# Second residual of two chunks on VectorE, ScalarE's splits and norms in other slots, first loads on another queue

### What does this kernel compute?

```python
x = layernorm(x + linear_attn(x))          # cumulative: num = Q.cumsum(K V), den = Q.cumsum(K)
x = layernorm(x + cross_attn(x, ctx))      # mask keeps j % n_q == i: one key per query, else the mean
h = silu(x @ w1.T * s1) * (x @ w2.T * s2)  # the gates, 256 -> 1024
h = gelu(h @ h1.T * t1); h = gelu(h @ h2.T * t2)
x = layernorm(x + (h @ w3.T) * s3)
```

### Which lines change?

It touches five places. (1) VectorE instead of GpSimd adds the second residual of chunks 2 and 3, in slots 8 and 11 of the first gates; chunks 0 and 1 stay on GpSimd. (2) ScalarE's `hi` split of chunk 1 goes from slot 2 to slot 4 and its first norm of chunk 2 from slot 4 to slot 6; VectorE's `lo` split goes from slot 4 to slot 5. (3) GpSimd's first factors wait for the norm that read the ones before. (4) The first loads of `ctx_chunk` and `xt` are issued by SyncE behind `xT` of chunk 1, not by ScalarE. (5) The state's last update in the last chunk and the product with the zero state in the first are left out, on TensorE and VectorE.

```diff
             load_xT(1)
+            load_ctx(0)
+            load_xt(0)
             sp.wait_ge(wvo_done, 1)
 ...
             def first_factors(n, done):
+                if n:
+                    pool.wait_ge(x1_made, n)
                 factors(mv_made[0], norm_ready[0], 0, n, done)
 ...
             load_block(1)
-            second_residual(2)
             first_factors(3, 10)
 ...
             nc.gpsimd.dma_start(W_out[:, :], ffn_w[:, W3:WCOLS]).then_inc(got_W_out, 16)
-            second_residual(3)
 ...
-            act.dma_start(ctx_chunk[0][:, :, :], ctx_feat[:, :, 0:T]).then_inc(got_ctx[0], 16)
-            act.dma_start(xt[0][:, :, :], x_tok[0]).then_inc(got_xt[0], 16)
 ...
                     if s == 0:
-                        if i == 4:
-                            first_norm(CHUNKS - 2)
                         if i == 2:
                             keep_x2T(1)
+                        if i == 4:
                             split_x_hi(1)
+                        if i == 6:
+                            first_norm(CHUNKS - 2)
                         if i == 9:
                             first_norm(CHUNKS - 1)
 ...
-                for t in range(TT):
+                for t in range(TT - 1 if n == CHUNKS - 1 else TT):
                     dve.wait_ge(state_step, TT * n + t + 1)
 ...
+            def second_residual(n):
+                dve.wait_ge(x1_made, n + 1)
+                dve.wait_ge(u_copied, n + 1)
+                to = x2_all[:, n, :].rearrange("p (t d) -> p t d", d=D)
+                nc.vector.tensor_tensor(to, res1[n % 2][:, :, :], ub[n % 2][:, :, :], ALU.add).then_inc(res2_made, 1)
 ...
                         if i == 1:
                             first_moments(CHUNKS - 2)
-                        if i == 4:
+                        if i == 5:
                             split_x_lo(1)
                         if i == 6:
                             first_moments(CHUNKS - 1)
+                        if i == 8:
+                            second_residual(CHUNKS - 2)
+                        if i == 11:
+                            second_residual(CHUNKS - 1)
 ...
-                for t in range(TT):
+                for t in range(TT - 1 if n == CHUNKS - 1 else TT):
                     mm = nc.tensor.matmul(delta_ps[:, t, :], kv[:, t, 0:KH], kv[:, t, KH:2 * KH + 1], start=True, stop=True)
 ...
-                pe.wait_ge(state_step, TT * (n + 1) + 1)
+                pe.wait_ge(state_step, TT * (n + 1) + (n < CHUNKS - 1))
                 for t in range(TT):
                     cols = slice(t * P, (t + 1) * P)
-                    nc.tensor.matmul(numT_ps[:, cols], kv1[n % 2][:, t, KH:2 * KH + 1], sT[:, t, :], start=True, stop=False)
-                    mm = nc.tensor.matmul(numT_ps[:, cols], state[:, state_of(n, t), :], qT[n % 2][:, cols], start=False, stop=True)
+                    carried = n > 0 or t > 0
+                    mm = nc.tensor.matmul(numT_ps[:, cols], kv1[n % 2][:, t, KH:2 * KH + 1], sT[:, t, :], start=True,
+                                          stop=not carried)
+                    if carried:
+                        mm = nc.tensor.matmul(numT_ps[:, cols], state[:, state_of(n, t), :], qT[n % 2][:, cols], start=False,
+                                              stop=True)
```

### What does the profiler show before the change?

How to read it: one execution, slowest core, us unless ns; L and a number is a source line. 1 busy time by engine, 2 the same in 40 slices (tenths; PEclk the granted TensorE clock), 3 DMA queues, 4 the chain that set the end, 5 groups by cost and what they waited for, 6 DMA issues and landing times.

```text
span 367.7 us, 5049 instructions
## 1 busy us (share of the span) xinstructions
PE 356.0 (97%) x1772; PEld 297.1 (81%) x1772; DVE 279.7 (76%) x561; ACT 234.3 (64%) x417; POOL 69.2 (19%) x109
## 2 busy tenths in 40 slices
PE   8999999988999999999999999999999999999993
PEld 4888898867788888788889987878888888888893
DVE  4358878699999689695768559977759959666784
ACT  2144465965559867977868247557788677785812
POOL 2302463346041201000100201000010011000033
PEclk9999999999999999999999999999999999999998
DMA  7997892268787865797576114106676874970002
GB/s 230 343 253 262 271 340 87 77 208 147 199 283 253 257 201 159 213 231 224 179 227 192 60 60 144 49 3 183 194 208 176 239 230 131 275 212 2 0 30 92
DMA packets 28047, 65.47 MB, mean 178 GB/s; under 512 B 2225, under 2 KB 3186, under 8 KB 27634
## 3 DMA queue, kind: packets, MB, share of 16 engines
q0 software_dynamic: 17632, 36.70, 37.3%
q1 hardware_dynamic: 9314, 26.81, 21.2%
q10 hardware_dynamic: 1072, 1.59, 1.2%
HBM read 52.51 MB, written 8.39 MB: 166 GB/s over the span
## 4 chain that ended last, share of the span: by engine, by line
PE 87%; ACT 4%; DVE 3%; DMA 2%; issue 2%; SPq 0%; POOLq 0%; POOL 0%; DVEq 0%; ACTq 0%
PE ps L1409 55%; PE ps L1369 9%; PE ps L1430 8%; PE ps L1278 3%; DMA wout<-in_wout 2%; PE ps L1291 2%; PE ps L1336 2%; PE ps L1241 1%; PE ps L1237 1%; ACT R L670 1%; DVE R L1036 1%; ACT res L583 1%; PE ps L1261 1%; PE ps L1300 1%; PE ps L1301 1%
## 5 line engine op out<-in xcount | busy, mean ns | idle before, releaser
L1409 PE MATMUL ps<-Z_hi,a_blk 128*128 128x512 f32 x448 | 174.5, 390 | 0.7 <-issue 0.6
L1409 PE MATMUL ps<-Z_lo,a_blk 128*128 128x512 f32 x448 | 174.3, 389 | 0.0
L989 DVE TENSOR_TENSOR Z_lo<-R,Z_hi 128x512 fp32r<-128x512 f32 x128 | 81.7, 695 | 41.7 <-ACT Z_hi L648 41.7
L1409 PEld LDWEIGHTS ps<-Z_hi,a_blk 128*128 128x128 f32 x448 | 84.1, 188 | 19.3 <-issue 1.8
L1409 PEld LDWEIGHTS ps<-Z_lo,a_blk 128*128 128x128 f32 x448 | 84.1, 188 | 17.4
L648 ACT CAST Z_hi<-R 128x512 fp32r<-128x512 f32 x128 | 70.4, 622 | 6.7 <-DVE R L1036 6.7
L701 ACT ACTIVATE R<-ps,scales 128x512 f32<-128x512 f32 x48 | 30.8, 687 | 13.9 <-PE ps L1409 13.9
L512 POOL DMA_DIRECT2D a_blk<-weight_sums x16 | 14.1, 881 | 114.9 <-PE ps L1409 114.7
L1036 DVE SCALAR_TENSOR_TENSOR R<-ps,scales,R 128x512 f32<-128x512 f32 x32 | 23.7, 745 | 10.3 <-ACT R L670 10.2
L1430 PE MATMUL ps<-W_out,Z_hi 128*128 128x256 f32 x128 | 30.9, 284 | 0.0
L1430 PE MATMUL ps<-W_out,Z_lo 128*128 128x256 f32 x128 | 30.8, 283 | 0.0
(11 more groups left out here) (115 smaller groups left out, 478.4 us busy)
## 6 DMA issues: line engine op xcount, KB each, us to landing
a_blk<-weight_sums POOLq DMA_DIRECT2D x16, 1024.0 KB, 5.6
a_blk<-in_ffn_w POOLq DMA_DIRECT2D x12, 1024.0 KB, 5.9
w_orig<-in_ffn_w SPq DMA_DIRECT2D x32, 352.0 KB, 3.3
prep<-in_ffn_w POOLq DMA_DIRECT2D x8, 512.0 KB, 8.4
weight_sums<-prep SPq DMA_DIRECT2D x2, 2048.0 KB, 8.8
W<-in_ffn_w POOLq DMA_DIRECT2D x1, 2048.0 KB, 9.0
x2T_kept_rows<-x2T_all SPq DMA_DIRECT2D x4, 512.0 KB, 2.6
xT<-in_x_feat SPq DMA_DIRECT2D x3, 512.0 KB, 10.3
```

Of the source, the lines that this page charges most:

```text
L989: nc.vector.tensor_tensor(Z[z][1][:, k, :], raw[:, k, :], Z[z][0][:, k, :].bitcast(F32), ALU.subtract).then_inc(z_ready[z], 1)
L1409: mm = nc.tensor.matmul(ps[:, banks[m], :], a[:, k, m * P:(m + 1) * P], z[part][:, k, :], start=(FRESH[p] and k == 0 and part == 0), stop= ...
```

### How long did it take before?

| what | value |
|---|---|
| time, median of 3 (lowest to highest) | 369.45 us (369.17 to 369.53) |
| the profiled execution: time, span of the profile | 369.43 us, 367.7 us |
| TensorE matmuls busy | 356.0 us, 97% |
| VectorE busy | 279.7 us, 76% |
| ScalarE busy | 234.3 us, 64% |
| GpSimd busy | 69.2 us, 19% |
| granted TensorE clock, mean | 0.995 |
| chain that ended last, TensorE's share | 87% |

### Faster or slower?

Run time went down by 0.61%.

The changed kernel took 367.11 us (median of 6; 366.70 to 367.65) against 369.45 us (369.00 to 369.75). The ratio is 0.9939, with a 95% interval of 0.9926 to 0.9951: 2.3 us or 0.6% faster.

What follows compares the result with a forecast made beforehand. The prediction took TensorE to bound the kernel where the change acts. It summed 1.8 + 0.22 + 0.15 + 0.3 = 2.5 us, from 369.45 to 366.95, and said 367.0 us, 8 times in 10 between 365.9 and 368.6.

Steps and rivals of the forecast that it cites:

- The add on GpSimd stops VectorE, and not the wait for its result: First gates: during GpSimd's second-residual adds, two VectorE subtractions took 1.77 and 3.35 us, not 0.68 and 0.69; 3.75 us extra.
- Each add costs VectorE 1.22 us, as a subtraction of the same size does: First gates, VectorE: each moved add takes 1.22 us like the 128x1024 subtraction, so 2.44 us come in and 3.75 go.
- The norm of chunk 2 fits into slot 6, where TensorE has two slots in hand: First gates, ScalarE: the 1.97 us norm moves beside chunk 3's moments on VectorE; TensorE has some two slots in hand.
- The gates give back 1.8 us and 0.15 us of waits stay: First gates: TensorE then waits only for the last product, some 0.15 us, so about 1.8 us come back.
- The 1.94 us of idle time that the sum started from: First gates, slices from 80 to 95 us: TensorE loses 0.92, 0.42 and 0.60 us waiting for VectorE's gate product.
- Dropped matmuls, 0.37 us: Attention, where TensorE is busy throughout: two pairs of small matmuls go, giving 0.22 us and 0.15 us.
- The order of the first loads, 0.3 us: First loads: the new order gives back at most the 0.84 us wait for wout; 0.3 us taken, bytes being the same.
- The forecast's route to slower: First gates: late split for slot 8, norm delaying silus of slots 7, 8; 2 us each, about 371 us; slower chance 0.05.

### Why was the prediction right?

The measured change is 2.34 us (369.45 to 367.11 us, ratio 0.9939 [0.9926, 0.9951]); 2.45 us were forecast. The main cause is the one that the forecast named: two adds on GpSimd no longer stop VectorE in the first gates, the 16 slots of products (60 to 95 us) in which TensorE waits for VectorE. While GpSimd added a 128x1024 tile, a VectorE subtraction with both inputs in SBUF stood still until the add was over. In the kernel before that stretched two subtractions from 0.7 us to 1.77 and 3.35 us, and TensorE waited for VectorE's gate products behind them. GpSimd's first add in the kernel before, in the time of the subtraction of 1.77 us that starts at 76.52:

```profile
75.33 2.41 POOL L486 TENSOR_TENSOR x_all<-res,ub 128x1024 f32<-128x1024 f32 x1 [2.90 <-ACT res L583]
```

and TensorE's waits there from 60 to 95 us (us in total, times, longest):

```profile
PE ps L1369 <- DVE R L1036: 2.0, 3, 0.9
```

The adds moved to VectorE cost 2 x 1.22 us there and gave back 3.75 us. That the sum came so close is partly luck: the gates gave back more than their term (2.16 against 1.8 us), and the dropped matmuls and the order of the loads together less than theirs (0.32 us at most by medians, against 0.67).

- *The add on GpSimd stops VectorE, and not the wait for its result.* Right, and shown from both sides. With only the two adds moved, the kernel took 367.84 us against 369.52 us. With only the two adds put back into the changed kernel it took 369.76 us. With one add more on GpSimd in the changed kernel, of which nobody uses the result, it took 369.58 us, and a subtraction grew from 0.68 to 2.85 us. Part of the last two times is a fall of TensorE's clock behind the longer wait; the executions that seem to be without it took 369.12 and 369.10 us. What is stopped are instructions with two SBUF inputs: beside a running add, a gate product that reads PSUM and one tile of SBUF took its usual 0.72 us, and statistics over one tile their usual 1.40. The Trainium skill says in "SBUF — State Buffer", section "Who interferes with whom", that a VectorE instruction with two SBUF inputs contends with a GpSimd instruction that reads SBUF. The traces here agree, with subtractions of 1.77 to 3.40 us. In the section "Summary: rules for kernel authors" the same page of the Trainium skill has the one that issues second block until the first is over. The traces agree that the block lasts to the end of the other instruction; who issued first they don't settle, since three of the stopped subtractions began their records 0.36 to 0.40 us before the add's.
- *Each add costs VectorE 1.22 us, as a subtraction of the same size does.* Right: 1.208 and 1.217 us.
- *The norm of chunk 2 fits into slot 6, where TensorE has two slots in hand.* Right: TensorE shows no wait in the gates before their end. Adds and moved slots together took 367.47 us, against 367.84 us for the adds alone (run beside other samples of the kernel before, 369.63 and 369.52 us), and the gates shrank by a further 0.4 us. With the adds put back on GpSimd and the slots left moved, the kernel took 369.76 us, no less than before; how much of that is the clock's fall and not the slots is open.
- *The gates give back 1.8 us and 0.15 us of waits stay.* Both sizes were too small. Adds and slots brought 2.16 us by medians (369.63 to 367.47), and the gates went from 34.01 to 31.80 us; 0.6 us of waiting stay at their end. The 1.94 us of idle time that the sum started from was too small. A matmul's record is 0.39 us long while the next starts 0.23 us after it, so a pause below 0.16 us doesn't show as idle time, and a longer one shows 0.16 us too short. With 141 matmul records in either, TensorE was busy for 31.91 us in the gates before (60.50 to 94.50) and for 31.21 us after (59.90 to 91.70): 0.70 of the 2.21 us had counted as busy time.
- *Dropped matmuls, 0.37 us.* Nearly right in the traces: from the first product of wv and wout to the gates it took 50.46 to 50.47 us in three traces with them and 50.12 to 50.13 in five without, 0.34 us less. By medians dropped matmuls and loads' order together brought 0.08 us alone (369.52 to 369.44) and 0.32 us on top of the rest (367.47 to 367.15), the first with an interval that ends at 0.44 us. In one execution the lead was lost to a later wait for a piece of the weights.
- *The order of the first loads, 0.3 us.* Not confirmed. With the dropped matmuls it made a term of 0.67 us, and the two measured 0.08 and 0.32 us, as said above; it was never run alone. The first product of wv and wout started at 10.04, 10.04 and 10.54 us in three traces with the old order, and at 9.79, 9.94, 10.01, 10.11 and 10.20 in five with the new. The first and the fourth of these five are the same kernel, so this start moves by 0.32 us without any change, as much as the term. The wait for wout is gone in both traces of the changed kernel, but there the small product just ahead of it began at 8.01 and 8.11 us, against 7.25 us in the kernel before. That isn't shown to be the order's doing either: it began at 8.11 us in one trace with the old order, and at 6.71 us in one with the new.

The forecast's route to slower, the split too late for slot 8 and the norm in slot 6 holding back slot 10, did not occur: with both moves made, TensorE was busy for the whole of 75 to 90 us.

### What carries over to other kernels?

Look in the timeline for instructions of VectorE that take several times what their group takes, and see whether GpSimd runs an elementwise operation in that time; a group's mean can hide one. The stop of 1.77 us is one of 128 in its group (mean 695 ns, against 684 after), and the one of 3.35 us one of 16 (850 ns, against 682). Where VectorE feeds the bottleneck, the work of 2.4 us on an idle GpSimd can cost more there than the 1.2 us that VectorE needs for it. A gain expected from another order of the same loads is best put at zero until it is larger than what the start varies by from one execution to the next (9.79 and 10.11 us here, in one and the same kernel).

### What did the runs show of the hardware beside that?

- The granted TensorE clock fell from 2.4 to 1.2 GHz (0.55 and 0.60 of full in two stretches of 2 us) behind a single wait of 1.86 us, in a kernel otherwise full. It made 16 matmuls take 5.53 us, not 3.92. In the changed kernel with the spare add it fell to 0.50 behind one of 1.91 us. Behind waits of 0.9 us at the longest, as in the trace of the kernel before, no such fall was seen in the gates. It seems not to come in each execution: those of the kernel with the adds put back have medians of 369.12 or 370.17 us, by their mean clock, but only one of the slower ones was traced. So a wait of TensorE that grows from 0.9 to 1.9 us can cost some 1 us more than its length.
- The start of a record isn't the moment from which an instruction has its inputs. The subtraction of 3.40 us began its record 0.40 us before GpSimd's add did (85.95 and 86.35 us) and still ended 0.57 us after that add's end. In all seven cases of the traces the stopped subtraction ended 0.54 to 0.57 us after the add, about what a whole one needs (consecutive ones start 0.60 us apart). Whether VectorE's record begins too early or GpSimd's too late isn't shown.
- GpSimd seems to wait in its turn: with the adds put back, its 128x4 add at 80.49 us took 0.65 instead of 0.20 us, beside the subtraction that ran from 80.52 us on and ended at 81.08. That is one case.
